# ScalarE's order in the expert steps: both similarity copies moved ahead of the second half of the exponentials

## The chip, the cores and the metric

The kernel runs on one core of a Trainium2 chip. The metric is the time of one launch on the device, in microseconds (us), taken as the median of several launches; less is better. The engines are named as in the profile: PE is TensorE (PEld its weight loads), ACT is ScalarE, DVE is VectorE, POOL is GpSimd, SP is SyncE.

## What is computed

Four layers over 1250 nodes of width 512, each added to its input after a layer norm. The first and third are graph layers, the fourth is attention with a router. The change is in the second, a layer of experts chosen by product keys. Cut to what matters:

```
q = x @ w_q * (1.0 / np.sqrt(1.0 + BN_EPS))
sim = jnp.einsum('pbnhd,hkpd->pbnhk', queries, keys)      # 2 x 8 heads x 256 keys
v0, i0 = top_k(sim[0], 16);  v1, i1 = top_k(sim[1], 16)
all_scores = v0[..., :, None] + i0[..., None, :]          # as the reference has it
scores, pk_indices = top_k(all_scores, 16)
h = einsum('bnd,bnhkd->bnhk', q, weights_down[pk_indices])
h = gelu(h) * softmax(scores)
out = einsum('bnhk,bnhkd->bnd', h, weights_up[pk_indices])
```

The kernel needs the first factor's similarities of each node with 8 heads times 256 keys, the 16 largest of each head with their indices, the 16 largest pair sums, the exponentials of those, and the products with 256 expert rows.

## The kernel before

The program is written out engine by engine. Each engine runs its own list of instructions in the order written and waits on semaphores that the others raise. The nodes are cut into ten tiles of 125 rows (`TILES`).

The expert layer is a pipeline over tiles. Every engine has a function `peer_step(t)` of its own, which does the work of up to four tiles: the second graph layer and the layer norm of tile t, the queries, similarities and down products of tile t-1, the choice of the pairs of tile t-2, and the sum and the next layer norm of tile t-3. `all_steps` writes out steps 0 to 2, runs steps 3 to 9 as a loop (`Fori`), and writes out steps 10 to 12, in which the pipeline drains. The parts whose tile does not exist are left out (`there`). Step 10 is therefore the last with similarities (tile 9), with no tile 10 behind it, and step 11 has only the pairs of tile 9 and the end of tile 8.

What the parts do, with their lines:

- TensorE: `front_query` (L1773), `sage_rows` (L1710), `front_sims(t-1, 0)` (L1826, 1024 columns for heads 0 to 3), `front_hidden` (L1773 again, the down products), `front_sims(t-1, 1)`, `up` (L1856), the second graph layer (L1766, L1717), `back_upper` and `back_lower` (L1836, the weights of the chosen experts). In steps 10 to 12 it fills in sums of the third layer (L1735). Both similarities use one pair of PSUM banks (`psSim`), so the second matmuls wait for the first copy.
- ScalarE: `queries_S` (L927), `rows_T` (L919, copies transposed rows of tile t), `sims` (L933, copies four heads' similarities out of PSUM), `exps` (L949 and L953, exponentials of the pair sums of four heads), `hidden` (L939, the down products out of PSUM), `mask` (L961, which pairs were chosen), `chosen_exps` (L966), `tanh` (L943, for the gelu), `up_S` (L985), `diagonals` (L974, eight of them), `norm_high` (L829 to L843), `weights_S` (L980).
- VectorE: per step eight stages of `pick_stage` (L1418, L1420) for tile t-2, then ten of `top_stage` (L1388, L1390, L1392) for tile t-1, and between them the graph layer's pieces, and `inv_sums` (L1425, L1428).
- GpSimd: per step `pair_scores` (L691 to L705, builds the sums that VectorE picks from), `coefficients` (L762), `shift` (L733), `chosen` (L713, waits for the mask), `gelu_tile` (L740 to L745, waits for `hidden`), `chosen` again, `residual2` (L766), `lower_rows` (L723), `gelu_half` (L750), `norm_scale` (L627, L630) and `norm_low` (L635). `norm_low` waits for the last of `norm_high`; `pair_scores` of the next step stands behind it in GpSimd's list.

Two waits of ScalarE stand on GpSimd's work: `tanh` on the third part of `gelu_tile`, and `norm_high` on `residual2`.

Of the kernel before, what the change touches and what calls it, by code (L numbers as in the profile page):

```python
# [69 lines left out]
def build(nc, a, out):  # L70

    ctx = ExitStack()
    with ctx:
# [392 lines left out]
        def there(t):  # L466
            return not isinstance(t, int) or 0 <= t < TILES
# [17 lines left out]
        def picked(t, s, k):  # L485

            return 8 * t + PICK_ORDER.index((s, k)) + 1
# [331 lines left out]
        def _(act):  # L819
            def norm_high(t, x, high, sem_, pool_sem, done):  # L820

                n = 6 * t
                rows_ = x[0:ROWS, ds(t, 1), :]
                o = norm_x[0:ROWS, :].unsqueeze(1)
                if x is xs:
                    act.wait_ge(x2_done, t + 1 + FREE)
                act.wait_ge(done, t + FREE)
                act.nop(nofuse=True)
                nc.scalar.activation(o, rows_, ACT.Copy, accum_out=ln_s[0:ROWS, 0:1]).then_inc(sem_, 1)  # L829
                act.wait_ge(sem_, n + 1)  # L830
                nc.scalar.mul(ln_s[0:ROWS, 1:2], ln_s[0:ROWS, 0:1], -1.0 / D).then_inc(sem_, 1)
                act.wait_ge(sem_, n + 2)
                act.nop(nofuse=True)
                nc.scalar.activation(o, rows_, ACT.Square, bias=ln_s[0:ROWS, 1:2], accum_out=ln_s[0:ROWS, 2:3]
                                     ).then_inc(sem_, 1)
                act.wait_ge(pool_sem, 2 * t + 2)
                act.nop(nofuse=True)
                nc.scalar.activation(o, rows_, ACT.Identity, bias=ln_s[0:ROWS, 1:2]).then_inc(sem_, 1)
                act.wait_ge(sem_, n + 4)
                act.nop(nofuse=True)  # L840
                nc.scalar.mul(o, o, ln_s[0:ROWS, 3:4]).then_inc(sem_, 1)
                act.wait_ge(sem_, n + 5)
                nc.scalar.copy(high[0:ROWS, ds(t, 1), 0, :], o).then_inc(sem_, 1)  # L843
# [72 lines left out]
            def rows_T(t):  # L916
                act.wait_ge(s1_tr, t + 1)
                act.wait_ge(f_q, t + FREE)
                nc.scalar.copy(colB[:, :, :], psTr).then_inc(s1_trT, 1)  # L919

            def front(t):
                act.wait_ge(f_tr, t + 1 + FREE)
                nc.scalar.copy(colB[:, :, :], psTr).then_inc(f_trT, 1)

            def queries_S(t):
                act.wait_ge(f_q, t + 1 + FREE)
                nc.scalar.mul(colA[:, :, :], psQ, BN_SCALE).then_inc(f_qT, 1)  # L927

            def sims(t, c):
                act.wait_ge(f_sim, 2 * t + c + 1)  # L930
                if c == 0:
                    act.wait_ge(p_top, 10 * t + FREE)
                nc.scalar.copy(sim[0:ROWS, 4 * c:4 * c + 4, :].rearrange("p h k -> p (h k)"),  # L933
                               psSim.rearrange("p a b -> p (a b)")).then_inc(f_simS, 1)

            def hidden(t):
                act.wait_ge(f_hid, t + 1 + FREE)
                act.wait_ge(g_done, t + FREE)
                nc.scalar.copy(hidT[:, :], psHid).then_inc(f_hidT, 1)  # L939

            def tanh(t):
                act.wait_ge(g_pool, 4 * t + 3)
                nc.scalar.activation(gt1[:, :], gt1[:, :], ACT.Tanh, scale=GELU_C).then_inc(g_tanh, 1)  # L943

            def exps(t, k):

                hs = slice(4 * k, 4 * k + 4)
                act.wait_ge(p_pick, picked(t, 0, k))
                nc.scalar.mul(nz[0:ROWS, hs], z16[0:ROWS, hs, 0], -1.0).then_inc(p_nz, 1)  # L949
                act.wait_ge(p_nz, 2 * t + k + 1)  # L950
                act.wait_ge(p_pick, picked(t, 1, k))
                for h in range(4 * k, 4 * k + 4):
                    last = nc.scalar.activation(grid[0:ROWS, h, :], grid[0:ROWS, h, :], ACT.Exp,  # L953
                                                bias=nz[0:ROWS, h:h + 1])
                last.then_inc(p_exp, 1)

            def mask(t, k):

                hs = slice(4 * k, 4 * k + 4)
                act.wait_ge(p_pick, picked(t, 3, k))  # L960
                nc.scalar.activation(left[0:ROWS, hs, :], left[0:ROWS, hs, :], ACT.Relu, scale=MASK_SCALE,  # L961
                                     bias=nhalf[0:ROWS, 0:1]).then_inc(p_mask, 1)

            def chosen_exps(t):
                act.wait_ge(p_shift, t + 1)
                nc.scalar.activation(e16[0:ROWS, :, :], e16[0:ROWS, :, :], ACT.Exp).then_inc(p_e16, 1)  # L966

            def diagonals(t):

                act.wait_ge(p_rz, t + 1)  # L970
                act.wait_ge(b_p, t + FREE)
                act.nop(nofuse=True)
                for h in range(HEADS):
                    last = nc.scalar.mul(diag[0:ROWS, h, :], ident[0:ROWS, 0:ROWS], rz[0:ROWS, h:h + 1])  # L974
                last.then_inc(p_diag, 1)

            def weights_S(t):
                act.wait_ge(b_p, t + 1 + FREE)
                act.wait_ge(b_up, t + FREE)
                nc.scalar.copy(coef[:, :], psP).then_inc(b_pS, 1)  # L980

            def up_S(t):
                act.wait_ge(b_up, t + 1 + FREE)
                act.wait_ge(x2_done, t + FREE)
                nc.scalar.copy(ups[0:ROWS, :], psUp).then_inc(b_upS, 1)  # L985

            def peer_step(t):
                if there(t - 1):
                    queries_S(t - 1)
                if there(t - 2):  # L990
                    exps(t - 2, 0)
                if there(t):
                    rows_T(t)
                if there(t - 1):
                    sims(t - 1, 0)
                if there(t - 2):
                    exps(t - 2, 1)
                if there(t - 1):
                    hidden(t - 1)
                if there(t - 2):  # L1000
                    mask(t - 2, 0)
                if there(t - 1):
                    sims(t - 1, 1)
                if there(t - 2):
                    mask(t - 2, 1)
                    chosen_exps(t - 2)
                if there(t - 1):
                    tanh(t - 1)
                if there(t - 3):
                    up_S(t - 3)  # L1010
                if there(t - 2):
                    diagonals(t - 2)
                if there(t - 3):
                    norm_high(t - 3, xs, xA, ln3_act, ln3_pool, ln3_done)
                if there(t):
                    front(t)
                if there(t - 2):
                    weights_S(t - 2)

            all_steps(act, peer_step)  # L1020


# [1125 lines left out]
```

## Time and profile before

| | |
|---|---|
| median of 3 launches | 1030.85 us (1030.76 to 1032.33) |
| the profiled launch | 1030.69 us |
| its span, first to last instruction | 1027.9 us |
| busy: PE, DVE, ACT, POOL | 94%, 65%, 44%, 21% of the span |
| mean granted TensorE clock | 0.989 |
| the expert steps with all engines at work | from about 190 to 485 us in the span |

The span is from the first to the last instruction of the profiled launch; the launch takes 2.8 us more. The shares are means over stages that have different limits, so a stage has to be read by itself.

### The profile page before, as it was taken

The numbers are of one execution on the slowest core, as the hardware profiler recorded it, in microseconds if no ns is written. First come the engines' busy times: TensorE is split into PE (matmuls) and PEld (weight loads), VectorE is DVE, ScalarE is ACT, GpSimd is POOL, SyncE is SP. The second block draws the span as 40 slices with busy tenths as digits, with TensorE's granted clock in tenths as the row PEclk, the third lists the DMA queues.
The fourth block names the chain that finished last, engine by engine and source line by source line (L and its number), as shares of the span: only waits on it lengthen the run. The fifth ranks groups of instructions, "written<-read, shape, count | busy, mean of one in ns | idle before, by whom it ended". The sixth has DMA issues, their size and how long they took to land.

```text
span 1027.9 us, 21560 instructions
## 1 busy us (share of the span) xinstructions
PE 969.1 (94%) x7340; PEld 701.4 (68%) x7340; DVE 666.0 (65%) x1954; ACT 451.8 (44%) x1034; POOL 213.2 (21%) x357
## 2 busy tenths in 40 slices
PE   4999998989999999897999899999999999999997
PEld 2555566657777777587777545547888878888875
DVE  6999662499999999990132354306676666766663
ACT  6535311144555555464211333315555555555552
POOL 3211000155666666774000000000000000000000
PEclk9999999999999999899999899999999999999999
DMA  5600100000000000220000053200000000000000
GB/s 139 173 2 1 52 12 1 12 12 12 11 10 10 10 10 11 82 79 3 1 1 3 0 156 67 50 1 1 2 10 10 10 10 0 10 10 10 10 0 21
DMA packets 23405, 26.29 MB, mean 26 GB/s; under 512 B 7752, under 2 KB 14152, under 8 KB 23346
## 3 DMA queue, kind: packets, MB, share of 16 engines
q1 hardware_dynamic: 23345, 25.48, 8.9%
q8 instruction: 40, 0.66, 0.3%
q14 instruction: 20, 0.16, 0.1%
HBM read 19.06 MB, written 2.56 MB: 21 GB/s over the span
## 4 chain that ended last, share of the span: by engine, by line
PE 67%; DVE 22%; issue 5%; ACT 3%; DMA 1%; DVEq 1%; POOL 1%; SPq 0%; ACTq 0%; POOLq 0%
PE ps L1766 11%; PE ps L2090 10%; PE ps L2073 8%; PE ps L1998 7%; DVE i L1390 6%; PE ps L2048 5%; PE ps L1773 5%; PE ps L2049 4%; PE ps L1786 4%; DVE v L1388 4%; DVE work L1420 4%; PE ps L1662 3%; PE ps L1673 3%; DVE z L1418 3%; DVE work L1392 3%
## 5 line engine op out<-in xcount | busy, mean ns | idle before, releaser
L1092 ACT ACTIVATE adj<-ps,nmax 125x226 f32<-125x226 f32 (+3 forms) x160 | 123.6, 778 | 103.7 <-DVE nmax L1555 89.7
L1555 DVE TENSOR_REDUCE nmax<-ps 125x1 f32<-125x1250 f32 x80 | 115.7, 1446 | 32.0 <-PE ps L2049 31.0
L2073 PEld LDWEIGHTS ps<-ident,adj 125*125 125x125 f32 x800 | 118.4, 187 | 17.7 <-issue 0.8
L2073 PE MATMUL ps<-ident,adj 125*125 125x125 f32 x800 | 128.1, 274 | 0.7 <-DVE wC L1571 0.3
L813 POOL COPY adj<-rinv 125x512 f32<-125x512 f32 x10 | 6.1, 613 | 426.8 <-DVE rinv L1593 426.8
L1766 PE MATMUL ps<-wD,colB 128*125 128x512 f32 x200 | 91.2, 599 | 1.7 <-DVE colB L1588 0.9
L2048 PE MATMUL ps<-adj,regA 128*125 128x512 f16 (+2 forms) x240 | 84.8, 353 | 1.3 <-ACT adj L1092 1.2
L2049 PE MATMUL ps<-adj,regA 128*125 128x512 f16 (+2 forms) x240 | 81.0, 338 | 0.0
L1766 PEld LDWEIGHTS ps<-wD,colB 128*125 128x125 f32 x200 | 36.1, 187 | 44.7 <-issue 44.7
L1390 DVE FIND_INDEX8 i<-v,work 125x8 uint32<-125x256 f32 x160 | 64.0, 419 | 0.0
L1388 DVE MAX8 v<-work 125x8 f32<-125x256 f32 x160 | 55.2, 411 | 11.3 <-ACT work L933 11.3
L1459 DVE TENSOR_TENSOR xs<-xs,ps 125x512 f32 (+1 forms) x10 | 6.9, 688 | 76.3 <-PE ps L1640 76.3
L2090 PE MATMUL ps<-wA,work 125*64 125x125 f32 x400 | 51.5, 275 | 0.0
L2090 PE MATMUL ps<-wB,work 125*64 125x125 f32 x400 | 51.5, 275 | 0.0
L2090 PE MATMUL ps<-regB,work 125*64 125x125 f32 x400 | 51.4, 275 | 0.0
L2090 PE MATMUL ps<-wC,work 125*64 125x125 f32 x400 | 51.4, 275 | 0.0
L1717 PEld LDWEIGHTS ps<-adj,regB 125*128 125x128 f16 x800 | 46.7, 99 | 6.4 <-DVE regB L1327 2.7
L1735 PEld LDWEIGHTS ps<-adj,regA 125*128 125x128 f16 x800 | 45.0, 97 | 7.2 <-issue 5.1
L1717 PE MATMUL ps<-adj,regB 125*128 (+1 forms) x800 | 47.5, 222 | 2.2 <-DVE regB L1327 2.2
L1735 PE MATMUL ps<-adj,regA 125*128 125x125 f16 x800 | 45.9, 218 | 3.9 <-issue 2.4
L2090 PEld LDWEIGHTS ps<-wC,work 125*64 125x64 f32 x400 | 42.1, 136 | 4.7 <-issue 0.2
L2090 PEld LDWEIGHTS ps<-wA,work 125*64 125x64 f32 x400 | 42.0, 136 | 4.7
(267 smaller groups left out, 2109.9 us busy)
## 6 DMA issues: line engine op xcount, KB each, us to landing
xres<-in_x SPq DMA_DIRECT2D x10, 250.0 KB
out_x<-adj SPq DMA_DIRECT2D x10, 250.0 KB
adj<-adj SPq DMA_DIRECT2D x8, 208.5 KB, 4.0
regA<-in_x SPq DMA_DIRECT2D x1, 1500.0 KB
wA<-in_Wl0T SPq DMA_DIRECT2D x1, 1024.0 KB, 13.5
wB<-in_Wr0T SPq DMA_DIRECT2D x1, 1024.0 KB, 19.0
wC<-in_Wl1T SPq DMA_DIRECT2D x1, 1024.0 KB, 16.5
wD<-in_Wr1T SPq DMA_DIRECT2D x1, 1024.0 KB, 18.6
```

Source lines behind the costliest of these rows:

```text
L1092: nc.scalar.activation(probs[h % 2][:, lo:hi], psScore(h % 2)[:, lo:hi], ACT.Exp, bias=nmax[0:ROWS, h:h + 1], accum_out=psum_p[0:ROWS, i, ...
L1388: last = nc.vector.max(best, keys)
L1390: last = nc.vector.max_index(i16[0:ROWS, h, eight], best, keys)
L1555: nc.vector.tensor_reduce(nmax[0:ROWS, h:h + 1], psScore(h % 2), X, ALU.max, negate=True).then_inc(a_max, 1)
L1717: return mm(psAgg[:, f, :], x[0:ROWS, k, i, 128 * f:128 * f + 128], counts(k)[0:ROWS, at], start=start, stop=stop)
L1735: return mm(psSum[t][:, f, :], xA[0:ROWS, k, i, 128 * f:128 * f + 128], counts(k)[0:ROWS, t * ROWS:(t + 1) * ROWS], start=start, stop=stop)
L1766: last = mm(o, lhs[:, f, :], w[:, f, :], start=start and f == 0, stop=stop and f == FC - 1)
L1998: return mm(o, w[:, f, 128 * c:128 * c + 128], x4T[:, f, at], start=f == 0, stop=f == FC - 1)
L2048: mm(o, q, key_h[:, h, lo:hi], start=True, stop=False)
L2049: last = mm(o, q, key_l[:, h, lo:hi], start=False, stop=True)
L2073: last = tr(psTP[bank][:, ROWS * (k - lo):ROWS * (k - lo + 1)], probs[h % 2][:, ROWS * k:ROWS * (k + 1)], idr)
L2090: last = mm(psPV[DHEAD * i:DHEAD * (i + 1), c, :], vals[:, k, DHEAD * h:DHEAD * (h + 1)], probT[h % 4][:, k, :], start=k == 0, stop=k == T ...
```

## The change

Only ScalarE's list of a step is written in another order. `rows_T` and the first `sims` now stand ahead of the first `exps`, the second `sims` stands ahead of the second `exps`, and `hidden` and both `mask` follow the exponentials. No instruction of work is added or removed.

```
             def peer_step(t):
                 if there(t - 1):
                     queries_S(t - 1)
-                if there(t - 2):
-                    exps(t - 2, 0)
                 if there(t):
                     rows_T(t)
                 if there(t - 1):
                     sims(t - 1, 0)
+                if there(t - 2):
+                    exps(t - 2, 0)
+                if there(t - 1):
+                    sims(t - 1, 1)
                 if there(t - 2):
                     exps(t - 2, 1)
                 if there(t - 1):
                     hidden(t - 1)
                 if there(t - 2):
                     mask(t - 2, 0)
-                if there(t - 1):
-                    sims(t - 1, 1)
-                if there(t - 2):
                     mask(t - 2, 1)
                     chosen_exps(t - 2)
```

In the loop (steps 3 to 9), ScalarE's list from the queries on was this before; the line numbers are those of the bullets above, and ISA and REGISTER_ALU rows are waits and their registers:

```order
L927 ACTIVATE colA<-ps 128x500
L948 ISA
L949 ACTIVATE nz<-z 125x4
L950 ISA
L951 REGISTER_ALU
L953 ACTIVATE work<-work,nz 125x136 x4
L919 COPY colB<-ps 128x500
L930 ISA
L932 ISA
L933 COPY work<-ps 125x1024
L948 REGISTER_ALU
```

And this now:

```order
L927 ACTIVATE colA<-ps 128x500
L919 COPY colB<-ps 128x500
L930 ISA
L932 ISA
L933 COPY work<-ps 125x1024
L948 ISA
L949 ACTIVATE nz<-z 125x4
L950 ISA
L951 REGISTER_ALU
L953 ACTIVATE work<-work,nz 125x136 x4
L930 REGISTER_ALU
L933 COPY work<-ps 125x1024
```

The row copy and the first similarity copy moved ahead of four exponentials, and the second similarity copy now follows those four directly.

In step 10, which has no tile of its own (no L919), ScalarE's list was this before:

```order
L927 ACTIVATE colA<-ps 128x500
L949 ACTIVATE nz<-z 125x4
L953 ACTIVATE work<-work,nz 125x136 x4
L933 COPY work<-ps 125x1024
L949 ACTIVATE nz<-z 125x4
L953 ACTIVATE work<-work,nz 125x136 x4
L939 COPY hidT<-ps 128x250
L961 ACTIVATE work<-work,nhalf 125x544
L933 COPY work<-ps 125x1024
L961 ACTIVATE work<-work,nhalf 125x544
L966 ACTIVATE e<-e 125x128
L943 ACTIVATE gt<-gt 128x250
```

And this now:

```order
L927 ACTIVATE colA<-ps 128x500
L933 COPY work<-ps 125x1024
L949 ACTIVATE nz<-z 125x4
L953 ACTIVATE work<-work,nz 125x136 x4
L933 COPY work<-ps 125x1024
L949 ACTIVATE nz<-z 125x4
L953 ACTIVATE work<-work,nz 125x136 x4
L939 COPY hidT<-ps 128x250
L961 ACTIVATE work<-work,nhalf 125x544 x2
L966 ACTIVATE e<-e 125x128
L943 ACTIVATE gt<-gt 128x250
L985 COPY ups<-ps 125x512
```

Between the first similarity copy and the first mask stood four exponentials and the copy of the down products; now these and the second similarity copy with four more exponentials stand there.

GpSimd's list is the same before and now. From step 10's first mask product to step 11's first pair sums it reads:

```order
L713 TENSOR_TENSOR work<-work 125x544
L740 TENSOR_TENSOR gt<-hidT 128x250
L743 TENSOR_SCALAR gt<-gt 128x250
L745 TENSOR_TENSOR gt<-gt,hidT 128x250
L713 TENSOR_TENSOR work<-work 125x544
L766 TENSOR_TENSOR xs<-xs,ups 125x512
L723 TENSOR_TENSOR work<-work 125x512 x2
L750 TENSOR_SCALAR gt<-gt 128x250
L627 TENSOR_SCALAR ln_s<-ln_s 125x1
L630 TENSOR_TENSOR ln_s<-ln_s,nhalf 125x1
L635 TENSOR_TENSOR regA<-norm_x,regA 125x512
L691 CAST i16f<-i 125x64
```

Nothing moved here; the first row waits for ScalarE's first mask, the last but one for ScalarE's `norm_high`.

## Rows read from the trace of the kernel before

**Rows 1.** One turn: us, busy PE, PEld, DVE, ACT, POOL (count), granted clock, DMA.

```profile
296.13:323.16 27.03, 26.07 (x203) 18.79 (x203) 25.99 (x121) 15.36 (x38) 17.05 (x27) 1.00 0.03 9
```

**Rows 2.** Timeline, VectorE: first pick of two turns; brackets: idle before, releaser.

```profile
296.13 0.91 DVE L1418 MAX8 z<-work 125x8 f32<-125x136 f32 x4 [0.48 <-POOL i16f L691]
...
323.16 0.50 DVE L1418 MAX8 z<-work 125x8 f32<-125x136 f32 x2 [0.47 <-POOL i16f L691]
```

**Rows 3.** Timeline, VectorE: step 10's second similarities; step 11's first two picks.

```profile
441.02 1.41 DVE L1388 MAX8 v<-work 125x8 f32<-125x256 f32 x4 [0.71 <-ACT work L933]
...
455.51 0.91 DVE L1418 MAX8 z<-work 125x8 f32<-125x136 f32 x4
...
457.64 1.70 DVE L1418 MAX8 z<-work 125x8 f32<-125x136 f32 x8
```

**Rows 4.** The chain that ended last, 464 to 485 us: start, us, what.

```profile
464.58 0.30 DVE zsum L1425
...
472.59 0.37 ACT coef L980
...
484.01 1.16 POOL regA L635
```

**Rows 5.** Timeline of one turn of the loop: TensorE, ScalarE, GpSimd.

```profile
298.60 2.05 PE L1773 MATMUL ps<-colA,wdT 128*128 128x125 f32 x16
...
302.77 0.75 ACT L961 ACTIVATE work<-work,nhalf 125x544 f32<-125x544 f32 x1
...
309.56 2.43 ACT L974 ACTIVATE diag<-ident,rz 125x125 f32<-125x125 f32 x8 [1.77 <-DVE rz L1428]
...
313.89 0.19 POOL L627 TENSOR_SCALAR ln_s<-ln_s 125x1 f32<-125x1 f32 x1 [2.10 <-ACT norm_x L834]
```

**Rows 6.** Timeline, TensorE in step 10: second similarities; weight products.

```profile
438.41 1.13 PE L1826 MATMUL ps<-wB,colA 64*125 64x512 f32 x4
...
447.49 3.79 PE L1836 MATMUL ps<-diag,work 125*128 125x125 f32 x32
```

**Rows 7.** Timeline, ScalarE in step 10.

```profile
436.66 0.99 ACT L933 COPY work<-ps 125x1024 f32<-125x1024 f32 x1
...
439.25 0.74 ACT L961 ACTIVATE work<-work,nhalf 125x544 f32<-125x544 f32 x1
439.90 0.99 ACT L933 COPY work<-ps 125x1024 f32<-125x1024 f32 x1
...
443.37 0.41 ACT L943 ACTIVATE gt<-gt 128x250 f32<-128x250 f32 x1 [1.62 <-POOL gt L745]
443.68 0.57 ACT L985 COPY ups<-ps 125x512 f32<-125x512 f32 x1
444.54 2.43 ACT L974 ACTIVATE diag<-ident,rz 125x125 f32<-125x125 f32 x8 [0.29 <-DVE rz L1428]
446.88 0.61 ACT L829 ACTIVATE norm_x<-xs 125x512 f32<-125x512 f32 x1
```

**Rows 8.** Timeline, GpSimd: end of step 10 and start of step 11.

```profile
444.59 1.27 POOL L766 TENSOR_TENSOR xs<-xs,ups 125x512 f32<-125x512 f32 x1
...
452.07 1.16 POOL L635 TENSOR_TENSOR regA<-norm_x,regA 125x512 f16<-125x512 f32 x1 [2.36 <-ACT regA L843]
...
453.18 0.24 POOL L691 CAST i16f<-i 125x64 f32<-125x64 uint32 x1
...
453.79 0.24 POOL L694 TENSOR_TENSOR work<-v,work 125x32 f32<-125x32 f32 x1 [0.37 <-DVE work L1398]
...
454.23 1.05 POOL L700 TENSOR_TENSOR work<-v,i16f 125x512 f32<-125x512 f32 x1
```

**Rows 9.** Timeline, TensorE after two idle stretches; granted clock behind the first.

```profile
425.94 1.09 PE L1636 MATMUL ps<-ident,row 125*128 125x125 f32 x4 [3.70 <-DVE row L1371]
...
467.75 3.81 PE L1836 MATMUL ps<-diag,work 125*128 125x125 f32 x32 [2.31 <-issue]
```

**Rows 10.** As rows 1, for the start of step 10.

```profile
425.90:430.30 4.40, 4.36 (x21) 4.36 (x22) 4.40 (x20) 0.57 (x1) 2.49 (x5) 0.50 0.22 86
```

More of the change, by code:

```diff
@@ L989, in peer_step @@
                     queries_S(t - 1)
-                if there(t - 2):
-                    exps(t - 2, 0)
                 if there(t):
@@ L995, in peer_step @@
                     sims(t - 1, 0)
+                if there(t - 2):
+                    exps(t - 2, 0)
+                if there(t - 1):
+                    sims(t - 1, 1)
                 if there(t - 2):
@@ L1001, in peer_step @@
                     mask(t - 2, 0)
-                if there(t - 1):
-                    sims(t - 1, 1)
-                if there(t - 2):
                     mask(t - 2, 1)
```

## The prediction

> **What bounds the kernel now.** I read the busy time by window first, to find which engine sets the pace of the expert steps. One turn of the loop lasts 27.03 us, and VectorE is busy for 25.99 of them, ScalarE for 15.36, GpSimd for 17.05 [rows 1]. TensorE's 26.07 look as full, but its matmuls run beside its waits; who waits for whom tells more. In the timeline VectorE's first pick comes at 296.13 and at 323.16, one turn apart, and the only idle time of more than 0.2 us in the turn is the 0.48 ahead of that first pick, at the loop's seam [rows 2]. So in steps 3 to 9 VectorE runs without a gap, and what ScalarE does earlier or later is worth nothing while VectorE does not wait for it.
>
> It does wait in the drain. In step 10 VectorE waits 0.71 us for the second similarity copy; and in step 11 the picks of the last tile begin at 455.51 [rows 3]. From there the chain of waits runs through VectorE, ScalarE's diagonals, its norm and its weight copy at 472.59, and ends in GpSimd's last norm part at 484.01, after which TensorE starts the third layer's ends [rows 4]. Nothing after 455 us has a second strand that finishes later than this one. So the question is what the new order does to the start of step 11.
>
> **The change in the loop.** No work is added. The copies come earlier and the exponentials, the down products' copy and the masks later. The first copy no longer waits for exponentials, so TensorE starts the second similarities when its down products end, at 298.60 + 2.05 = 300.65 [rows 5]; they take 1.13 [rows 6], and the copy starts at about 301.8. In step 10 the list from the similarity copy over four exponentials and the down copy to the first mask ran without a wait: 439.25 - 436.66 = 2.59 us [rows 7]. It is the same list that now stands behind the second copy. So the first mask moves from 302.77 [rows 5] to 301.8 + 2.6 = 304.4, by 1.6 us, and GpSimd's mask product, gelu parts and what follows by as much. What takes this up: ScalarE idles 1.77 ahead of the diagonals, which wait for VectorE, and GpSimd idles 2.10 ahead of the norm's scale, which waits for ScalarE [rows 5]. Both are larger than 1.6, so from there on the turn is as before, with 0.2 and 0.5 us to spare. Priced at 0. If the cover were gone, ScalarE's norm would slip, then GpSimd's, which serves VectorE's own norm.
>
> **The change in step 10.** Here the queries come late against VectorE, since TensorE starts the step at half clock (below), and ScalarE's list is the strand that binds.
> 1. TensorE's second similarities end at 438.41 + 1.13 = 439.54, and they stand behind the down products, not behind the copy, so they stay there [rows 6]. The copy starts at 439.59, where it started at 439.90 [rows 7]. VectorE gains 0.3 of its 0.71 us of waiting.
> 2. The first mask follows 2.59 behind that copy: 442.18 where it was at 439.25 [rows 7], 2.93 later.
> 3. GpSimd's list is in order: mask product, three gelu parts, second mask product, residual. All of it shifts by 2.93, so ScalarE's tanh, which waits for the third gelu part, goes from 443.37 to 446.30, and ScalarE cannot pass it [rows 7].
> 4. Behind tanh, `up_S` starts 0.31 later and lasts 0.57; the diagonals start at 446.30 + 0.31 + 0.57 = 447.18 at the latest, where they started at 444.54 with 0.29 idle [rows 7]. With the usual overlap of a tenth I take 447.15: 2.6 later. They no longer wait for VectorE.
> 5. `norm_high` follows 2.34 behind (446.88 - 444.54), now at 449.5 [rows 7]. Its other wait, the residual, ends at 444.59 + 1.27 + 2.93 = 448.8 [rows 8], so it does not bind. The shift stays 2.6.
> 6. `norm_low` on GpSimd waits for ScalarE: 452.07 becomes 454.7, and ends at 455.8. The first row of `pair_scores` follows with no idle time: 453.18 becomes 455.8. Then 0.37 us of idle time ahead of the next row vanish [rows 8]. The shift is 2.6 - 0.37 = 2.2: the pair sums end at 454.23 + 1.05 + 2.2 = 457.5, where VectorE wanted to start at 455.51.
> 7. So VectorE starts the last tile's picks at about 457.7, 2.2 late. What it gained in 1 is lost here. Its third pick, at 457.64, waits for the second set of pair sums, which shift by the same 2.2 [rows 3].
>
> TensorE is later too: its weight products waited until 447.49 [rows 6] and now wait for the diagonals' end at 447.15 + 2.43 = 449.6, 2.1 us later. They end at 449.6 + 3.8 = 453.4, before ScalarE is ready for the weight copy at 454.5, and in step 11 TensorE idled 2.31 us ahead of the diagonals [rows 9]; these move by 2.2 with everything else. This is not a second term.
>
> **The sum.** Loop 0, step 10 and 11 +2.2, the rest of the chain [rows 4] shifts rigidly: 1030.69 + 2.2 = 1032.9 us. The profiled launch is 0.16 under the median of 1030.85, so I forecast 1033.0. The bounds of the size: 1.7, if each of the seams on ScalarE and GpSimd takes up 0.1 to 0.2 more than I allow, and 2.9, if none of the 0.37 and 0.29 is given back.
>
> **A clock that falls.** TensorE gets a new idle stretch, 447.6 to 449.6, of 2.0 us. In the trace the stretch of 3.70 us ahead of step 10 is followed by 4.4 us at a granted clock of 0.50, the lower level of 1.2 GHz [rows 9, 10], and four matmuls took 1.09; the stretch of 2.31 in step 11 is followed by products of 3.81, against 3.79 before it [rows 6, 9], so the clock stayed at 2.4 GHz. 2.0 is below the shorter one, so by the rows nothing falls. The page "TensorE: Matmul & The Clock Gate" of the Trainium skill (Part 1) says that the array's default is half rate and that activity releases it, an idle stretch taking it back; by that rule each new gap on TensorE speaks against the change, and the rival below prices it. For these two stretches the trace agrees with it.
>
> **The rivals.**
> - *It is absorbed (not slower).* GpSimd's lateness would end before VectorE's first pick of step 11. That needs the diagonals to start less than about 0.4 us later than before, so the first mask of step 10 less than 0.7 later instead of 2.9: for instance if TensorE's second similarities were ready earlier than their row says. For it: VectorE's wait of 0.71 does shrink by 0.3, GpSimd's spans are rough, and VectorE's list itself ends at 455.4. Against it: each link stands in a row with at most 0.37 of idle time. Result 1030.4 to 1031.0; half-absorbed 1031 to 1032.
> - *The loop slips too.* The spare 0.2 on ScalarE and 0.5 on GpSimd are small. If another 0.5 to 1 us of delay came in (a wait that my row does not show), GpSimd would reach VectorE's norm late, and each of seven turns would lose 0.1 to 0.5: 0.7 to 3.5 on top, 1033.7 to 1036.5. Against it: VectorE's norm has still over 1 us of slack behind GpSimd's.
> - *The clock falls in the new gap.* The products of 3.79 would take twice as long, as 1.09 against half of it, and the third layer's sums behind them too. TensorE would finish step 11's sums about 3 to 5 us late, of which its 2.31 of idle time covers the first part: 1 to 3 on top, 1034 to 1036.
> - *The order pays (faster).* The first copies come earlier in every turn. The whole wait of VectorE for them in the drain is 0.71, so the most that can be had there is 0.7, and a gain above 0.2% needs a cover I do not see: 1030.0 or a mishap of the reading.
>
> **How the numbers follow.** Chances: forecast 0.64, absorbed or half-absorbed 0.17, loop slips 0.09, clock falls 0.06, order pays 0.04. About 0.2%, 2.06 us, is what a measurement of this kernel can tell from no change; the forecast of +2.2 lies just above that. Of its 0.64, 0.43 fall above the bound and 0.21 below. So slower 0.43 + 0.09 + 0.06 = 0.58; within it 0.21 + 0.17 = 0.38; faster 0.04. The forecast alone gives 1032.4 to 1033.8. For 8 in 10 I take in most of the half-absorbed case and the lower part of the two slower ones: 1030.9 to 1034.6.
>
> **What the new profile would show.** The loop's turn still 27.03, and ScalarE's first mask about 1.6 us later in it. In step 10, VectorE's wait for the second copy 0.4 instead of 0.71; the first mask 2.9 later; the tanh, the diagonals and the norm about 2.6 later with no wait on VectorE ahead of the diagonals; GpSimd without idle time between its first two rows of step 11; VectorE idle about 2 us ahead of the first pick of step 11, with GpSimd named; the granted clock still 1.00 after TensorE's new gap. The forecast is wrong if the turn is longer than 27.1, if VectorE's first pick of step 11 is not late, or if something after it closes the gap again.

## The result and the profile after

| | before | after |
|---|---|---|
| median of 22 launches each, taken in turn on one chip | 1031.36 us (1029.42 to 1032.33) | 1033.13 us (1030.6 to 1035.45) |
| the profiled launch | 1030.69 us | 1032.34 us |
| its span | 1027.9 us | 1030.3 us |
| mean granted TensorE clock | 0.989 | 0.986 |

The ratio after to before is 1.0019, with a 95% interval of 1.0013 to 1.0025. By the ratio that is 1.96 us more (1.3 to 2.6); the two medians are 1.77 us apart. The changed kernel is slower, by an amount that lies just under the 2.06 us that I had set as the bound of what can be told.

The changed function has one line less, so TensorE's and VectorE's lines are one lower than before (L1417 for L1418). The profiled launch also runs earlier as a whole: VectorE's rows of step 10 (line 1370, 1371 before) start at 424.88 where they started at 425.36, and the first pick of the loop window at 295.65 where it was at 296.13 [rows 2]. This offset of 0.48 us arises ahead of the stretch that is compared. It is 0.59 at the rows of step 2 (235.73 against 236.32) and 0.48 from the rows of step 3 on (262.60 against 263.09), so the new order lost 0.1 us between these two. The experiments below agree: from the one to the other it is 26.87 to 26.92 us in the traces with the whole new order in the loop and no more than two spare copies in it, and 26.76 in the new order in step 10 alone and in the old order with the clock kept. I add the 0.48 to every start of after that is compared with one of before.

The loop. The same 27.03 us, taken by windows (busy PE, PEld, DVE, ACT, POOL with counts, granted clock, DMA):

```profile
296.13:323.16 27.03, 26.13 (x203) 18.79 (x202) 25.99 (x123) 15.60 (x38) 17.02 (x28) 1.00 0.03 9
```

VectorE is busy for the same 25.99 us [rows 1]. The timeline of one turn, all engines; in brackets the idle time ahead and who ended it:

```profile
295.65 0.91 DVE L1417 MAX8 z<-work 125x8 f32<-125x136 f32 x4 [0.48 <-POOL i16f L691]
...
301.27 1.01 ACT L933 COPY work<-ps 125x1024 f32<-125x1024 f32 x1 [0.42 <-PE ps L1825]
...
303.96 1.39 ACT L961 ACTIVATE work<-work,nhalf 125x544 f32<-125x544 f32 x2
...
309.08 2.43 ACT L974 ACTIVATE diag<-ident,rz 125x125 f32<-125x125 f32 x8
...
313.42 0.19 POOL L627 TENSOR_SCALAR ln_s<-ln_s 125x1 f32<-125x1 f32 x1 [0.44 <-ACT norm_x L834]
```

The first mask starts at 303.96 + 0.48 = 304.44, where it started at 302.77 [rows 5]: 1.67 later. The `x2` says that both masks now follow each other. The diagonals start at 309.56, as before to the hundredth, but the 1.77 us of idle time ahead of them are gone. GpSimd's norm scale starts at 313.90 against 313.89, and of its 2.10 us 0.44 are left. The cover held.

Step 10 and the start of step 11, the same view:

```profile
437.97 1.13 PE L1825 MATMUL ps<-wB,colA 64*125 64x512 f32 x4
...
439.15 1.01 ACT L933 COPY work<-ps 125x1024 f32<-125x1024 f32 x1 [0.58 <-PE ps L1825]
440.29 1.41 DVE L1387 MAX8 v<-work 125x8 f32<-125x256 f32 x4 [0.45 <-ACT work L933]
...
441.76 1.39 ACT L961 ACTIVATE work<-work,nhalf 125x544 f32<-125x544 f32 x2
442.58 1.34 POOL L713 TENSOR_TENSOR work<-work 125x544 f32<-125x544 f32 x1 [4.25 <-ACT work L961]
...
445.89 0.41 ACT L943 ACTIVATE gt<-gt 128x250 f32<-128x250 f32 x1 [2.55 <-POOL gt L745]
446.21 0.57 ACT L985 COPY ups<-ps 125x512 f32<-125x512 f32 x1
446.68 2.42 ACT L974 ACTIVATE diag<-ident,rz 125x125 f32<-125x125 f32 x8
...
449.00 0.62 ACT L829 ACTIVATE norm_x<-xs 125x512 f32<-125x512 f32 x1
...
449.20 3.81 PE L1835 MATMUL ps<-diag,work 125*128 125x125 f32 x32 [1.99 <-issue]
...
454.21 1.16 POOL L635 TENSOR_TENSOR regA<-norm_x,regA 125x512 f16<-125x512 f32 x1 [2.36 <-ACT regA L843]
455.31 0.24 POOL L691 CAST i16f<-i 125x64 f32<-125x64 uint32 x1
455.63 0.24 POOL L694 TENSOR_TENSOR work<-v,work 125x32 f32<-125x32 f32 x1
456.07 1.05 POOL L700 TENSOR_TENSOR work<-v,i16f 125x512 f32<-125x512 f32 x1
457.26 0.91 DVE L1417 MAX8 z<-work 125x8 f32<-125x136 f32 x4 [2.22 <-POOL work L700]
```

This is read from the top down. VectorE waits 0.45 us for the second copy instead of 0.71 [rows 3]. The masks are one group of two now, and behind them everything stands in a file: GpSimd's mask product, `tanh`, `up_S`, diagonals without idle time, the norm. At the bottom VectorE waits 2.22 us for GpSimd's pair sums, a wait that the trace of before does not have [rows 3, 8].

The chain that ended last, for the rows that answer to [rows 4]:

```profile
466.39 0.30 DVE zsum L1424
...
474.40 0.37 ACT coef L980
...
485.83 1.16 POOL regA L635
```

The weight copy is 474.88 against 472.59, and the last norm part 486.31 against 484.01: +2.29 and +2.30. What step 10 lost is handed on rigidly. The span of the profiled launch is 2.4 us longer (1030.3 against 1027.9): 2.30, less the offset of 0.48, and 0.58 more behind the last norm part (1030.3 - 485.83 against 1027.9 - 484.01). The launch as a whole is only 1.65 us longer, since the time outside the span was 2.0 us and not 2.8. So the two profiled launches agree with the loss of 1.96 partly by chance; the 2.30 of the stage is the firm number.

### The profile page after: what moved, and what is told of

The parts are those of the page before. It is cut to its first block, busy times and chain, and to the rows that moved or that the text cites. A ratio compares the mean times of both kernels' runs of the same rounds, so it can differ in the third digit from the quotient of the medians.

```text
span 1030.3 us, 21560 instructions
## 1 busy us (share of the span) xinstructions
PE 972.1 (94%) x7340; PEld 703.1 (68%) x7340; DVE 666.2 (65%) x1954; ACT 453.3 (44%) x1034; POOL 212.7 (21%) x357
## 4 chain that ended last, share of the span: by engine, by line
PE 68%; DVE 20%; issue 5%; ACT 3%; POOL 1%; DMA 1%; DVEq 1%; SPq 0%; ACTq 0%; POOLq 0%
PE ps L1765 11%; PE ps L2089 9%; PE ps L2072 8%; PE ps L1997 7%; DVE i L1389 5%; PE ps L2047 5%; PE ps L1772 5%; PE ps L2048 4%; PE ps L1785 4%; DVE v L1387 4%; PE ps L1661 3%; DVE work L1419 3%; PE ps L1672 3%; DVE z L1417 3%; DVE work L1391 2%
## 5 line engine op out<-in xcount | busy, mean ns | idle before, releaser
L1835 PE MATMUL ps<-diag,work 125*128 125x125 f32 x320 | 40.9, 284 | 5.0 <-issue 5.0
```

## The experiments

All times are medians of launches taken in turn with the kernel before on one chip. The profile of one launch gives a ruler that is free of the offset ahead of the stretch: from VectorE's rows of step 10 (425.36 before) to the first pick of step 11, and to GpSimd's last norm part (484.01 before).

| kernel | rows to pick | rows to last norm part | PE idle ahead of step 10 | its 16 products behind it |
|---|---|---|---|---|
| before | 30.15 | 58.65 | 3.70 | half clock |
| after | 32.38 | 60.95 | 3.70 | 3.62 (half clock) |
| old order in step 10 | 29.34 | 58.45 | 3.70 | 3.14 (part) |
| new order in step 10 alone | 32.33 | 60.91 | 3.70 | 3.62 (half clock) |
| pair sums first | 30.24 | 60.85 | 3.70 | 3.62 (half clock) |
| mask ahead of exponentials | 29.60 | 58.18 | 3.70 | 2.98 (part) |
| first half only | 29.34 | 57.84 | 3.70 | 1.95 (full clock) |
| new order, clock kept | 29.59 | 58.16 | 1.48 | 1.95 (full clock) |
| old order, clock kept | 29.34 | 57.85 | 1.48 | 1.95 (full clock) |
| new order, two spare copies in each turn of the loop | 29.61 | 58.19 | 2.40 | 1.95 (full clock) |

### Is it the loop or step 10?

Two kernels split the change by step. In `peer_step` of ScalarE both orders are written out, and a condition picks one:

```
+                if isinstance(t, int) and t == TILES:
+                    ... one order ...
+                else:
+                    ... the other order ...
```

The new order in steps 0 to 9, the old one in step 10:

> The new order in steps 0 to 9, the old one in step 10. Theory (the loss arises in step 10 alone, since VectorE runs through steps 3 to 9 without a gap and both late strands are taken up in each turn): within 0.3 us of the kernel before, ratio 1.000; the turn of the loop stays 27.03; VectorE starts step 11's first pick without a wait. Rival (the seven turns of the loop lose a little each, as the spare time there fell to 0.0 on ScalarE and 0.44 on GpSimd): all or half of the +2 us stays, ratio 1.001 to 1.002.

Measured: 1030.79 us, ratio 0.9994 (0.9986 to 1.0003). The loop's part of the change costs nothing that the launches can tell. By the ruler this launch has 0.6 us more to the last norm part than the old order with the clock kept (58.45 against 57.85), with the same time to the pick. That is a fall of the clock in step 11, behind an idle stretch as in [rows 9]:

```profile
467.32 5.40 PE L1856 MATMUL ps<-diag,work 125*128 125x125 f32 x32 [2.30 <-issue]
```

These products took 3.81 us in the kernel before.

The reverse, the new order in step 10 alone:

> The old order in steps 0 to 9, the new one in step 10 alone. Theory: the whole loss is here, +2.0 to +2.4 us against before, ratio 1.002; VectorE waits 2.2 us on GpSimd's pair sums ahead of its first pick of step 11, as in the changed kernel. Rival (loss in the loop): within 0.5 us of before, and no wait of 2.2.

Measured: 1033.05 us, ratio 1.0016 (1.0007 to 1.0025), 1.65 us by the ratio, a little under the 2.0 expected. Within the intervals that is the whole loss of the changed kernel. Its timeline has the same wait and the same gap on TensorE:

```profile
448.95 3.81 PE L1856 MATMUL ps<-diag,work 125*128 125x125 f32 x32 [2.00 <-issue]
...
457.02 0.91 DVE L1438 MAX8 z<-work 125x8 f32<-125x136 f32 x4 [2.24 <-POOL work L700]
```

So the cost sits in step 10. The rival that the loop slips has fallen.

### Is it the pair sums behind the norm?

If the loss is VectorE's wait, it should go when GpSimd builds the pair sums of tile 9 ahead of the late `norm_low`:

```
+                if isinstance(t, int) and t == TILES + 1:
+                    norm_low(t - 4, xA, ln3_act, ln3_done)
...
-                if there(t - 3):
+                if there(t - 3) and not (isinstance(t, int) and t == TILES):
```

> The new order everywhere, but GpSimd builds the pair sums of the last tile (step 11) ahead of the last part of tile 7's norm, which stood first. Theory (the loss reaches VectorE only because the pair sums stand behind a norm part that waits for ScalarE's late norm): VectorE's wait ahead of the first pick goes from 2.22 us to 0 to 0.1, and the time falls to +0.0 to +0.8 us against before; not quite 0, since TensorE waits for the norm part, now about 1.6 us later, before the third layer's second filling, and may reach the weight products 0.6 us late. Rival (VectorE is late for another reason, its own list or ScalarE's similarity copies): the wait stays above 1.5 us and the time stays at +2.

Measured: 1032.05 us, ratio 1.0004 (0.9995 to 1.0012). The wait did go, but the stage did not end earlier in the profiled launch (60.85). The timeline and a window show why:

```profile
456.62 0.91 DVE L1419 MAX8 z<-work 125x8 f32<-125x136 f32 x4
...
458.95 1.15 POOL L635 TENSOR_TENSOR regA<-norm_x,regA 125x512 f16<-125x512 f32 x1
...
460.16 5.34 PE L1736 MATMUL ps<-adj,regA 125*128 125x125 f16 x64 [2.44 <-POOL regA L635]
...
475.79 0.37 ACT L982 COPY coef<-ps 128x250 f32<-128x250 f32 x1 [0.53 <-PE ps L1837]
```

```profile
460.00:470.00 10.00, 9.84 (x121) 8.79 (x122) 5.06 (x33) 5.90 (x18) 9.21 (x12) 0.83 0.01 3
```

VectorE picks without a wait, but the normed rows that TensorE's sums need are now ready at 460.1. TensorE idles 2.44 us for them, and behind the gap its clock is down: 64 matmuls take 5.34 us, and 56 of the same took 3.24 ahead of it. The weight products end late, and ScalarE's copy waits for them. In this launch the strand was moved from VectorE to TensorE. It need not be so in each: of the eleven launches six, with the profiled one, had a mean granted clock of 0.984 and took 1032.6 us in the mean, and the other five had 0.986 and took 1030.8. The records do not say in which stage the clock of those was lower.

### Is it the first mask behind the exponentials?

The changed kernel, with `hidden` and the first `mask` ahead of the second half of the exponentials, in all steps:

```
-                if there(t - 2):
-                    exps(t - 2, 1)
                 if there(t - 1):
                     hidden(t - 1)
                 if there(t - 2):
                     mask(t - 2, 0)
+                    exps(t - 2, 1)
                     mask(t - 2, 1)
```

> The new order, but the copy of the down products and the first mask go ahead of the second half of the exponentials again, in all steps; both similarity copies stay early. Theory (what counts is how late the first mask of step 10 is: 2.96 us in the changed kernel against 0 before, less 0.3 idle ahead of the diagonals and 0.37 ahead of the pair sums): the mask is 1.5 us late, so VectorE's wait is about 0.8 us, time +0.6 to +1.0 against before. Rival (what counts is the place of the similarity copies or of the exponentials themselves): the wait stays at 2.2 and the time at +2.

Measured: 1031.24 us, ratio 1.0003 (0.9994 to 1.0012). The first mask comes back to 440.10, and the wait ahead of the pick shrinks to 0.21:

```profile
427.49 2.98 PE L1834 MATMUL ps<-diag,work 125*128 125x125 f32 x16
...
440.10 0.76 ACT L961 ACTIVATE work<-work,nhalf 125x544 f32<-125x544 f32 x1
...
445.03 2.43 ACT L974 ACTIVATE diag<-ident,rz 125x125 f32<-125x125 f32 x8
...
455.62 0.91 DVE L1416 MAX8 z<-work 125x8 f32<-125x136 f32 x4 [0.21 <-POOL work L700]
```

I had expected more of a wait. The first row tells why it was less: the 16 products took 2.98 us and not 3.62, so the half clock ended earlier in this launch, and ScalarE's strand began earlier. Counted from VectorE's rows, the first mask came at 14.08 us, 2.80 earlier than in the changed kernel (441.76 - 424.88 = 16.88). Of this 1.44 are the order: it stands 1.17 behind the start of the second copy (438.93) and not 2.61. The other 1.36 are the copy itself, which comes earlier by the clock. The median agrees with the step's mechanism (first mask behind exponentials), but the profile mixes two causes. That led to the next pair.

### Is the half clock at the start of step 10 a condition?

Step 9 has no graph sums of a tile 10 for TensorE, hence the 3.70 us of idle time ahead of step 10 [rows 9]. Fifty-six matmuls of no use, into a PSUM bank that is free there, fill part of it. The outputs are unchanged. The same edit is made in the changed kernel and in the kernel before:

```
+            def keep_busy(count):
+                pe.wait_ge(s1_aggT, TILES + FREE)
+                for n in range(count):
+                    f, k = n % FC, n // FC % TILES
+                    mm(psAgg[:, f, :], xB[0:ROWS, k, 0, 128 * f:128 * f + 128], ident_h[0:ROWS, 0:ROWS],
+                       start=True, stop=True)
...
+                elif t == TILES - 1:
+                    keep_busy(56)
```

In the changed kernel:

> The changed kernel, with 56 matmuls of no use ahead of TensorE's weight products in step 9, into a PSUM bank that is free there; they fill most of the 3.7 us for which TensorE idles before step 10. Theory (ScalarE's strand binds in step 10 only because TensorE starts that step at half clock and hands over the queries some 2.8 us late: 0.44 in the transposes, 1.67 in the weight products, 0.7 in the queries): the granted clock stays at 1.00, the queries come about 2.8 us earlier against VectorE, the first mask is at most 0.2 us later than in the kernel before, VectorE waits neither for the second copy nor for the pair sums, and the time is -0.4 to -1.0 us against before, 2.5 to 3 under the changed kernel. Rival (the new order costs its 2 us whatever the clock): VectorE still waits about 2 us for the pair sums and the time is +1 to +2.

In the kernel before:

> The kernel before, with the same 56 matmuls in step 9. Theory: the clock stays up, VectorE's wait of 0.71 us for the second copy in step 10 goes, and that is all that there is to gain: -0.4 to -1.0 us against before, the same time as the new order with the matmuls within 0.3. Rival (the half clock cost the chain all 2.8 us): -2 or more.

Measured: the new order 1030.41 us, ratio 0.9993 (0.9985 to 1.0002), and the old order 1029.48 us, ratio 0.9986 (0.9977 to 0.9995). The timeline of the new order with the clock kept:

```profile
420.45 3.24 PE L1862 MATMUL ps<-ident_h,regB 125*128 125x125 f16 x56
...
427.01 0.65 PE L1635 MATMUL ps<-ident,row 125*128 125x125 f32 x4 [1.48 <-DVE row L1370]
...
427.49 1.95 PE L1835 MATMUL ps<-diag,work 125*128 125x125 f32 x16
...
439.98 2.70 DVE L1387 MAX8 v<-work 125x8 f32<-125x256 f32 x8
...
456.01 0.91 DVE L1417 MAX8 z<-work 125x8 f32<-125x136 f32 x4 [0.21 <-POOL work L700]
```

Four matmuls take 0.65 us where they took 1.09 [rows 9]. VectorE does not wait for the second copy any more, and the wait of 2.22 is 0.21. By the ruler the new order costs 29.59 - 29.34 = 0.25 us at the pick and 58.16 - 57.85 = 0.31 at the end of the stage when the clock stays up, against 2.23 and 2.30 when it has fallen. The same four numbers say that the half clock costs the pick 30.15 - 29.34 = 0.81 us in the old order and 32.38 - 29.59 = 2.79 in the new. What takes the new order up at full clock stands in the two traces: against the old order with the clock kept its first mask is 2.06 us later, `tanh` 1.48, the diagonals 0.64, since ScalarE of the old order idles 0.75 us for VectorE ahead of them, and the pick 0.25. The added matmuls are not what does it: in the launch of the last row of the table, without them, the clock stayed up by itself, and the new order took 29.61 and 58.19. By the medians the difference of the two orders is 0.93 us, more than the 0.3 that I had expected, with intervals that overlap. So most of the loss needs the half clock.

The profiled launch of the new order was the slowest of its eleven (1033.04 us), but not by the expert stage: against the kernel before it had 1.06 us more ahead of VectorE's rows of step 10 and 2.7 behind the last norm part. The old order gained more than I had expected of it (1.4 us, 1.0 at most expected); by the ruler it gains 0.8 (58.65 to 57.85). Three of its eleven launches had a mean granted clock of 0.993 or 0.994 and took 1027.5 to 1028.0 us; the launches of before had 0.989 at most. The rest of the gain may lie in those, but none of them was profiled.

One more kernel added to the old order with the clock kept an earlier weight copy: `weights_S` of step 11 ahead of the last cast of `norm_high`.

> The kernel before, with the 56 matmuls and in step 11 ScalarE's copy of the weights ahead of the last cast of tile 8's norm. Theory: the weight products end at about 471.56 and the copy stood at 472.59 behind the cast at 472.06, so the chain of the last tile gains another 0.4 to 0.6 us: -1.0 to -1.5 against before. Rival (GpSimd or the third layer's sums end last anyway, as TensorE's 152 matmuls ended at 485.17 beside the norm's 485.16): no more than the kernel with the matmuls alone, and below what can be measured.

Measured: 1028.92 us, ratio 0.9982 (0.9973 to 0.9992), the lowest of all, and 1.8 us less than before where I had expected 1.0 to 1.5. It is not told apart from the kernel without the second edit, and by the ruler that edit does nothing (57.86 against 57.85). So the theory of this edit fell, and the rival stands.

### The first half of the change alone

`rows_T` and the first `sims` ahead of `exps`, and the second `sims` at its old place behind the first mask:

> Only the first part of the change: the row copy and the first similarity copy ahead of the first exponentials; the second copy stays behind the first mask. Theory (the lateness of step 10's first mask counts, and here the second copy too): both are later by the four exponentials that no longer hide behind TensorE's similarities, 1.2 us; VectorE waits 1.9 us for the second copy in step 10 instead of 0.7, and the time is +0.9 to +1.4 us. Rival (only the second similarity copy's move costs): within 0.3 us of before.

Measured: 1031.66 us, ratio 1.0012 (1.0001 to 1.0023). This does not settle how the loss divides between the halves: the median allows 0.1 to 2.4 us, and in the profiled launch the clock did not fall at all ahead of step 10, so that no strand was late and the expected wait of 1.9 us could not be looked for. Its ten launches spread widely, from 1028.25 us (the profiled one, mean granted clock 0.992) to 1035.16 (0.981).

```profile
425.42 0.65 PE L1635 MATMUL ps<-ident,row 125*128 125x125 f32 x4 [3.70 <-DVE row L1370]
425.90 1.95 PE L1835 MATMUL ps<-diag,work 125*128 125x125 f32 x16
```

It showed something else. The idle stretch is the same 3.70 us as in the other launches, and four matmuls still take 0.65.

### How much more would the loop bear?

Spare copies on ScalarE make its strand later in each of the seven turns of the loop. They write a free piece of a work buffer, and the outputs are unchanged. First in the kernel before, ahead of `hidden`, four or seven of them:

```
+            def spare(t, count):
+                for i in range(count):
+                    act.wait_ge(spare_set, count * (t - 3) + i + 1)
+                    nc.scalar.copy(work_f[0:ROWS, 5384:6144], zero_c[0:ROWS, 0:1].broadcast_to([ROWS, 760])
+                                   ).then_inc(spare_set, 1)
...
+                if not isinstance(t, int):
+                    spare(t, 4)
```

> The order of before everywhere, and in each of the seven turns of the loop (not in step 10) four spare copies of 760 columns on ScalarE ahead of the copy of the hidden layer: about 0.82 us each by an estimate from the copies of 1024 columns (0.99 to 1.01 us), 3.3 us in all, twice the 1.6 us by which the changed order delays the same strand. The outputs are unchanged. My theory puts the loop's cost of the changed order at nothing because two stretches of idle time take the delay up, 1.77 us ahead of the diagonals and 2.10 us ahead of the pair sums. By that cover alone 3.3 us leaves at most 1.2 to 1.5 us for each turn, 8 to 11 us over seven, if what follows has no spare time either; if VectorE's next pick has spare time of its own behind them, it costs 0 to 2 us: the time is then between 1031 and 1033. The rival (the loop slips with any delay of the strand) says 3.3 us for each turn, 23 us and 1054 us.

> The same with seven spare copies, about 5.75 us in each turn. The outputs are unchanged. My theory: the cover is gone (2.10 us and at most 1.3 us behind it), so 2.3 to 4 us come out for each of seven turns, 16 to 28 us: 1047 to 1059 us, and VectorE's first pick in the loop waits for a pair sum. The rival says 5.75 us for each, 40 us and 1071 us. A time within 2 us of the kernel before would say that ScalarE's strand has nothing to do with the loop's end.

Measured: 1049.32 us with four (ratio 1.0178, 1.0161 to 1.0195) and 1072.69 us with seven (ratio 1.0404, 1.0387 to 1.0422). My expectation failed in both, and both times lie nearer to the rival's. The fault is in the experiment: in the old order `hidden` stands ahead of the second similarity copy, so the spare copies made that late too, and VectorE waited for it. From the timeline with four:

```profile
311.29 1.00 ACT L934 COPY work<-ps 125x1024 f32<-125x1024 f32 x1
...
312.42 1.41 DVE L1399 MAX8 v<-work 125x8 f32<-125x256 f32 x4 [2.31 <-ACT work L934]
```

What it does show is that in the old order the second copy had less than 1 us to spare in the loop (3.3 us of delay, 2.31 of wait).

So the same copies were put into the changed kernel, where both similarity copies stand ahead of `hidden` and only the strand of the masks is delayed, by two and by four copies:

> The changed kernel, and in each of the seven turns of the loop (not in step 10) two spare copies on ScalarE ahead of the copy of the hidden layer, behind both copies of the similarities, 1.64 us by the 0.820 us of one: the strand of the masks, tanh, diagonals and low norm alone is later by 1.64 us more than in the changed kernel. The outputs are unchanged. My theory: the cover of the changed kernel's loop is 0.44 us ahead of GpSimd's first instruction of the low norm; behind it on GpSimd stand the 1.34 us in which it waits for VectorE's variance, so 1.64 us would cost 0 to 0.2 us for each turn: within 1 us of the changed kernel, 1033 to 1034 us. The rival (what the cover does not take goes to the loop's end) says 1.2 us for each of seven turns, 8 us, 1041 us.

> The same with four spare copies, 3.28 us. The outputs are unchanged. My theory: 0.44 and 1.34 us are used up, so GpSimd's reciprocal for the ReLU layer's norm and VectorE's rows behind it come 1.5 us later in each turn, which the loop passes on: 7 to 11 us, 1040 to 1044 us. The rival says 2.84 us for each turn, 20 us, 1053 us. A time within 1 us of the changed kernel would say that the masks' strand has more spare time in the loop than any row that I have read.

Measured with two: 1032.96 us, ratio 1.0021 (1.0008 to 1.0034), the time of the changed kernel. With four: 1048.07 us, ratio 1.0149 (1.0114 to 1.0184), above the 1044 that I had allowed. Of its four launches one, with a mean granted clock of 0.991, took 1042.21 us, and three, with 0.982 or 0.983, took 1047.4 to 1048.8. The timelines, first with two, then with four:

```profile
314.21 0.19 POOL L628 TENSOR_SCALAR ln_s<-ln_s 125x1 f32<-125x1 f32 x1 [0.22 <-ACT norm_x L835]
...
315.13 0.23 POOL L619 TENSOR_SCALAR rstd<-mv 125x1 f32<-125x1 f32 x1
...
316.15 0.53 DVE L1381 TENSOR_SCALAR row<-xs,mv,rstd 125x512 f32 x1
```

```profile
297.46 0.55 DVE L1381 TENSOR_SCALAR row<-xs,mv,rstd 125x512 f32 x1 [1.08 <-POOL rstd L622]
...
325.20 0.23 POOL L619 TENSOR_SCALAR rstd<-mv 125x1 f32<-125x1 f32 x1
...
326.12 0.55 DVE L1381 TENSOR_SCALAR row<-xs,mv,rstd 125x512 f32 x1 [1.09 <-POOL rstd L622]
```

With two, GpSimd's reciprocal still comes in time, and the turn is 27.03 us. With four, VectorE waits 1.08 us for it and the turn is 326.12 - 297.46 = 28.66 us, longer by 1.63, where I had expected 1.5. Five such turns are 8 us; the first two turns took 30.2 us each, with a wait of VectorE of 2.12 and 1.91 us for the chosen exponentials, which I did not foresee and did not follow. So behind the changed order the loop bears between 1.64 and 3.28 us more. The cover is larger than the 0.2 and 0.5 us that the prediction left over.

## Why the prediction was right

The forecast was 1033.0 us, +2.2, and the measurement is 1033.13 us, +1.96 by the ratio. That the two times lie within 0.13 us is partly luck: the kernel before was measured at 1031.36 beside it and not at the 1030.85 that the forecast started from. The steps, with the offset of 0.48 added to what was measured:

| step | predicted | measured |
|---|---|---|
| loop: first mask | 304.4 | 304.44 |
| loop: the turn | 27.03 | 27.03 |
| 1: second copy; VectorE's wait | 439.59; 0.4 | 439.63; 0.45 |
| 2: first mask | 442.18 | 442.24 |
| 3: tanh | 446.30 | 446.37 |
| 4: diagonals | 447.15 | 447.16 |
| 5: norm | 449.5 | 449.48 |
| 6: `norm_low`; pair sums end | 454.7; 457.5 | 454.69; 457.60 |
| 7: first pick of step 11 | 457.7 | 457.74 |
| TensorE's weight products; gap | 449.6; 2.0 | 449.68; 1.99 |
| last norm part | +2.2 | +2.30 |

*The loop at 0.* Right but for 0.1 us between steps 2 and 3, and shown by the kernel with the old order in step 10 (0.9994) and by the one with the new order there alone (1.0016). One sentence was too tight: "with 0.2 and 0.5 us to spare". The idle times were 0 and 0.44 as said, but there is a second cover behind them, GpSimd's wait for VectorE's variance (1.34 us), and with 1.64 us of further delay the turn is still 27.03 us.

*Step 10.* Each link came within 0.1 us. That a list of in-order engines can be shifted by hand like this rests on two things the trace shows: hardly any idle time between the links, and durations that did not change.

*The clock in the new gap.* Right for this gap: behind 1.99 us of idle time the products took 3.81 us [rows 6 has 3.79]. The reason given was weak. I argued by length, that the new gap is shorter than one of 2.31 us that did no harm. The runs show that length does not decide it: 3.70 us did no harm in one launch, and 2.44 us did in another. The new gap itself does not always go well either. In the changed kernel with two spare copies the same products behind the same gap fell to half clock:

```profile
445.80 5.43 PE L1846 MATMUL ps<-diag,work 125*128 125x125 f32 x32 [2.00 <-issue]
```

```profile
448.00:451.00 3.00, 3.00 (x19) 3.00 (x19) 2.90 (x13) 2.06 (x3) 0.65 (x2) 0.61 0.03 5
```

Of six profiled launches with this gap (1.99 or 2.00 us) that is the only one with a fall. So the rival of the falling clock can occur, and that it did not in the profiled launch is luck in part. Its price of 1 to 3 us was too high, as far as that one launch shows: the last norm part still came at 58.19, as in the new order with the clock kept (58.16). The fall in step 11 of the first experiment, behind 2.30 us, cost 0.6.

*The sum.* The profiled launch gives +2.30 to the end of the expert stage, and the ratio of the launches +1.96. What the prediction did not see is that the term of 2.2 has a condition. It took the half clock at the start of step 10 as a property of the kernel, but it comes in some profiled launches and not in others. With it the order costs 2.3 us, without it 0.3. If the fall came either whole or not at all, a loss of 1.96 would mean that it comes in (1.96 - 0.31) / (2.30 - 0.31) = 0.83 of the launches. This is a loose estimate: the interval of the ratio allows from 0.5 to all. Of the eight profiled launches with the 3.70 us gap, one for each of eight kernels, five show the fall whole, two in part and one not at all. Within the changed kernel the launches point the same way, though they do not say in which stage the clock was lower: 16 of the 22 had a mean granted clock of 0.986 and a mean span of 1031.3 us, and four had 0.988 and 1029.75.

*The rivals.* Absorption was given for the case that the diagonals start less than 0.4 us later than in the kernel before. With the clock kept up they start 19.01 us behind VectorE's rows, against 19.18 before (0.64 later than in the old order with the clock kept too), and VectorE's wait is 0.21. So this rival was a real one, decided by something other than I named: not by the second similarities alone but by the clock ahead of the whole step. The slipping loop did not occur. A gain did not occur either.

## What to carry to other kernels

In a software pipeline, price a reordering in the steady turns and in the written-out drain apart: here the seven turns had cover for it, and the last step had none, because TensorE ran at half clock there. When a chain of in-order lists is late, write down each link's start with its idle time and carry the shift through; it was right to a tenth of a microsecond. And look for a term's condition: a stretch at half clock in one profiled launch need not be in all of them, and filling the gap ahead of it gained 1.4 us in the old order (0.9986) and took the cost of the new one from 2.3 us to 0.3 by the ruler. A launch's mean granted clock, read beside its time, helps to see when a median mixes launches with such a fall and without.

## What the runs showed of the hardware

The half clock behind an idle stretch of TensorE does not follow from the stretch's length. In the profiled launches, behind 3.70 us the 16 products took 3.62 us in five kernels' traces, 3.14 and 2.98 in two and 1.95 in one. The page "TensorE: Matmul & The Clock Gate" of the Trainium skill (Part 1) says of the start of a kernel that the number of slow matmuls differs from run to run of one kernel. These traces show such a difference behind a gap inside the kernel, though each is of another kernel. Shorter stretches went both ways too: behind 1.99 and 2.31 us the 32 products took 3.81 us in the two kernels of this comparison, and behind 2.00 and 2.30 us they took 5.43 and 5.40 in two others; 2.40 us passed without a fall, 2.44 did not. In the kernel with four spare copies the same stretch of 2.23 us came in two turns running, the first followed by a slow piece and the second not:

```profile
267.79 0.65 PE L1646 MATMUL ps<-ident,row 125*128 125x125 f32 x4 [2.23 <-DVE row L1381]
268.27 2.83 PE L1846 MATMUL ps<-diag,work 125*128 125x125 f32 x16
...
298.06 0.65 PE L1646 MATMUL ps<-ident,row 125*128 125x125 f32 x4 [2.23 <-DVE row L1381]
298.55 1.95 PE L1846 MATMUL ps<-diag,work 125*128 125x125 f32 x16
```

```profile
270.00:273.00 3.00, 3.00 (x18) 3.00 (x17) 2.62 (x12) 0.37 (x1) 2.16 (x6) 0.57 0.19 70
...
298.00:302.00 4.00, 3.94 (x35) 3.94 (x36) 4.00 (x20) 1.57 (x4) 2.17 (x5) 1.00 0.21 61
```

In the first case the four matmuls behind the gap ran at full speed (0.65 us) and the clock went down only after them. So a fall may come some matmuls behind the gap, and a reader who looks only at the first row misses it.
